# ScalarE's order in the second feed-forward cycle: next pass's first gelu in front of this pass's second-layer gelu

## What was changed

Two places in ScalarE's list of a stage. Ahead of the loop, the first gelu of pass 5 is split: its half 0 goes in front of the third gelu of pass 3, its half 1 stays behind the second gelu of pass 4. In the loop, for `p` from 5 to 8, the first gelu of pass `p + 1` goes in front of the second gelu of pass `p`. The instructions and what each waits for are the same; the other engines' lists are untouched.

```diff
                     gelu1(i, 4)
                     gelu2(i, 3)
                     straight_out(i, 3, 1)
+                    gelu1(i, 5, [0])
                     gelu3(i, 3)
                     gelu2(i, 4)
-                    gelu1(i, 5)
+                    gelu1(i, 5, [1])
                     for p in range(CHUNKS + 1, PASSES + 1):
                         if p - 2 < UPDATES:
                             tanh4(i, p - 2)
                         if p <= UPDATES:
                             gelu3(i, p - 1)
+                            gelu1(i, p + 1)
                             gelu2(i, p)
-                            gelu1(i, p + 1)
                         else:
                             if p + 1 < PASSES:
                                 gelu1(i, p + 1)
```

## What the kernel has to compute

```python
x = x + xattn(layernorm(x), ctx, ctx, mask, W_out, scale, log_C)     # 16 heads, 120 keys
x = x + ffn(layernorm(x))

def ffn(x):                                  # a "cycle" is one turn of this loop
    gf = global_net(x.mean(axis=1, keepdims=True))
    out = x
    for _ in range(3):
        h = gelu(out @ w1 + b1)              # 256 -> 256, the first gelu
        h = gelu(h @ w2 + b2)                # 256 -> 128, the second gelu
        h = gelu(h @ w3 + b3)                # 128 -> 64, the third gelu
        tf = sigmoid(h @ w4 + b4)            # 64 -> 1, by a tanh
        coupling = 0.1 + adaptive_range * (0.7 * gf + 0.3 * tf - 0.5) * 2.0
        out = out + coupling * twist(out)    # twist swaps and negates quarters of the features
    return out
```

## Where the time went without the edit

| | |
|---|---|
| measured time, median | 1058.44 us |
| profiled execution | 1058.27 us, its span 1056.4 us |
| granted TensorE clock, mean | 0.981 of full speed |
| TensorE busy | 974.1 us, 92% |
| ScalarE busy | 899.3 us, 85% |
| VectorE busy | 818.9 us, 78% |
| GpSimd busy | 604.4 us, 57% |
| chain that ended last | PE 46%, ACT 37%, issue 10%, POOL 3% |

### Profiler output for the unedited kernel

How to read it: one execution, slowest core, us unless ns; L and a number is a source line. 1 busy time by engine, 2 the same in 40 slices (tenths; PEclk the granted TensorE clock), 3 DMA queues, 4 the chain that set the end, 5 groups by cost and what they waited for, 6 DMA issues and landing times.

```text
span 1056.4 us, 21739 instructions
## 1 busy us (share of the span) xinstructions
PE 974.1 (92%) x7260; PEld 529.3 (50%) x7260; DVE 818.9 (78%) x1655; ACT 899.3 (85%) x1121; POOL 604.4 (57%) x1077
## 2 busy tenths in 40 slices
PE   5899999999999999999999999999999999997993
PEld 4556435564356544565445653556435654454432
DVE  3888785997869876887869978599786887687475
ACT  3899878997899978998789987899789997896575
POOL 3366715887069850898328980588706975087204
PEclk7999999999999999999999999999999999999897
DMA  5433001430023300332005310153002430021002
GB/s 119 89 60 60 6 2 31 118 89 1 2 69 91 78 1 1 90 92 57 2 1 119 89 30 1 30 119 90 0 2 70 94 75 1 1 49 38 11 1 80
DMA packets 191117, 51.70 MB, mean 49 GB/s; under 512 B 165920, under 2 KB 174624, under 8 KB 191008
## 3 DMA queue, kind: packets, MB, share of 16 engines
q1 hardware_dynamic: 191008, 50.31, 22.1%
HBM read 33.37 MB, written 16.78 MB: 47 GB/s over the span
## 4 chain that ended last, share of the span: by engine, by line
PE 46%; ACT 37%; issue 10%; POOL 3%; SPq 2%; DVE 1%; DMA 1%; ACTq 0%; POOLq 0%; DVEq 0%
ACT probs L939 17%; PE ps L1294 15%; ACT probs L945 13%; PE ps L1280 8%; PE ps L1264 6%; PE ps L1303 5%; ACT f_t L955 4%; PE ps L1184 4%; PE ps L1215 3%; PE ps L1200 2%; ACT h L997 1%; PE ps L1324 1%; ACT h L973 1%; PE ps L1334 1%; SPq L412 1%
## 5 line engine op out<-in xcount | busy, mean ns | idle before, releaser
L939 ACT ACTIVATE probs<-ps,u_scale 120x2048 f32<-120x2048 f32 x128 | 258.0, 2015 | 21.2 <-PE ps L1184 20.4
L945 ACT ACTIVATE probs<-probs,exp_bias,clip 120x2048 f32<-120x2048 f32 x128 | 275.6, 2153 | 0.1
L1294 PE MATMUL ps<-h,w 128*128 128x512 f32 x384 | 185.7, 606 | 9.9 <-ACT h L973 8.7
L1184 PE MATMUL ps<-q_t,k_t 32*120 32x256 f32 x2048 | 148.2, 403 | 26.7 <-ACT probs L939 25.9
L717 DVE STREAM_TRANSPOSE o_t<-ps 128x512 f32<-128x512 f32 x128 | 90.6, 708 | 71.5 <-PE ps L1200 71.2
L1215 PE MATMUL ps<-wo_t,of_t 128*128 128x256 f32 x512 | 143.5, 403 | 1.0 <-DVE xy L742 1.0
L498 POOL TENSOR_SCALAR tok_c<-tok_c,c_tok 128x32 f32<-128x32 f32 x8 | 2.3, 288 | 241.6 <-issue 241.6
L1200 PE MATMUL ps<-probs,va 120*32 120x256 f32 x2048 | 138.8, 389 | 1.3 <-ACT probs L945 1.3
L1184 PEld LDWEIGHTS ps<-q_t,k_t 32*120 32x120 f32 x2048 | 93.8, 179 | 63.8 <-issue 59.5
L1215 PEld LDWEIGHTS ps<-wo_t,of_t 128*128 128x128 f32 x512 | 86.9, 189 | 50.0 <-issue 41.7
L1294 PEld LDWEIGHTS ps<-h,w 128*128 128x128 f32 x384 | 67.5, 189 | 87.9 <-issue 58.4
(11 more groups left out here) (138 smaller groups left out, 1766.0 us busy)
## 6 DMA issues: line engine op xcount, KB each, us to landing
xy<-in_x_dram SPq DMA_DIRECT2D x64, 256.0 KB, 3.4
out_dram<-xy SPq DMA_DIRECT2D x64, 256.0 KB, 2.0
cbuf<-in_ctx_dram SPq DMA_DIRECT2D x64, 120.0 KB, 2.8
va<-in_ctx_dram SPq DMA_DIRECT2D x64, 120.0 KB, 3.6
tok_c<-coup SPq DMA_DIRECT2D x256, 0.5 KB, 2.0
move_v<-in_L_xattn_W_out_dram SPq DMA_DIRECT2D x1, 256.0 KB, 5.2
move_u<-in_L_ffn_cn_w_dram SPq DMA_DIRECT2D x1, 256.0 KB, 3.3
w<-in_L_ffn_cn_w_dram SPq DMA_DIRECT2D x1, 128.0 KB, 3.1
```

The lines of the kernel that those rows point to most:

```text
L939: eng.activation(probs[:, b % 2, n * HALF:(n + 1) * HALF, :].rearrange("k h q -> k (h q)"), banks(SCORE_BANK, 4)[0:KEYS, :], ACT.Tanh, sca ...
L945: eng.activation(p, p, ACT.Exp, scale=clip[0:KEYS, 0:1], bias=exp_bias[:, b:b + 1]).then_inc(s_exp, 1)
L1184: last = eng.matmul(banks(SCORE_BANK + r)[0:KEYS, odd * S:(odd + 1) * S], k_t[rows, b % 2, odd, n, :], q_t[rows, b % 2, n, :], start=True, ...
L1294: last = eng.matmul(banks(bank), w2[:, k, :], h1[:, p % 2, k, :], start=(k == 0), stop=(k == EK - 1))
```

## Measured

Change in run time: -0.23%.

The changed kernel takes 1056.64 us (median of 12 runs, 1055.61 to 1058.15), beside 1059.05 us for the kernel before (12 runs, 1057.30 to 1059.70). The ratio is 0.9977 with a 95% interval of 0.9969 to 0.9984: about 2.4 us faster, between 1.7 and 3.3 us. The profiled execution took 1056.83 us, its span is 1055.0 us, the granted clock 0.982.

What follows compares the result with a forecast made beforehand. It took TensorE, nearly gapless from pass 9 into the next attention scores, as the bound, so most stages keep 0.43 us. Eight stages gave 8 x 0.43 = 3.4 us, at most 5.2 us; forecast 1054.8 us, range 1052.8 to 1057.2.

Steps and rivals of the forecast that it cites:

- its own term: Product of pass 9 on TensorE: starts at about 283.2 instead of 283.64, 0.43 us kept per stage, 8 x 0.43 = 3.4 us.
- The class that it held most likely: Whole kernel: faster by over 0.2%, chance 0.78.
- The direction, and the place where the gain arises: TensorE ahead of the product of pass 9: 0.85 us idle disappears, nearly gapless from there into the next attention scores.
- The held-up second gelu: ScalarE, pass 7: behind the first gelu of pass 8, which meets its update, it begins near 279.3, half a microsecond late.
- begins about 0.65 us earlier, and VectorE's whole row of updates with it: Tanh of pass 3 on ScalarE, begun at 270.27 before, and VectorE's updates, begun at 270.98: both about 0.65 us earlier.
- The second part does not win by itself: New loop order on ScalarE: first gelu of pass 8 meets its update, so the second gelu starts half a microsecond late.
- The way to the other side: Second gelu's half microsecond adds up in passes 7 and 8: stages 0.1 us longer, 1059.2 us; slower by over 0.2%: 0.06.

## Looking back

### Why the prediction was right in direction and too high in size

The main cause of the 2.4 us: in each of the eight feed-forward stages TensorE no longer waits 0.85 us for the first gelu of pass 9, and gives most of that back by starting layer 3 of pass 7 late, 0.90 us of waiting for a second gelu that is held up on ScalarE. What remains, read in the second stage, is 0.26 us at the pass 9 product and 0.23 us at the end of the stage. Two runs show the two sides. With only the order at p = 8 swapped (first gelu of pass 9 in front of the second gelu of pass 8) and nothing else changed, the kernel took 1055.18 us, 0.9971 of the kernel before. With the whole change except that swap it took 1064.26 us, 1.0050.

The forecast was 1054.8 us, 3.6 us under the 1058.44 us that the kernel before had then; measured were 1056.64 us, 2.4 us under 1059.05 us, so 1.2 us of the distance is a gain that was too large and 0.6 us is the time of the kernel before in the later runs. The forecast lies 0.2 us below what its own term gives (1058.44 less 3.4 is 1055.0), and it says nothing of these 0.2 us. The class that it held most likely, faster by over 0.2%, came out by a narrow margin: 0.23%, with an interval from 0.16 to 0.31%.

- **The direction, and the place where the gain arises: right.** The prediction said that the wait ahead of the product of pass 9 disappears and that TensorE carries the rest into the next attention scores. It does: in the second stage, beside the kernel before, the start of this product and the length of the stage moved by the same amount to within 0.03 us with the whole change (-0.26 and -0.23 us), with only the first gelu of pass 5 split (-0.05 and -0.05), with only the new order in the loop (+0.21 and +0.24), with the whole change but the old order at p = 7, the second gelu of pass 7 in front of the first gelu of pass 8 (-0.92 and -0.89), and with the whole change but the old order at p = 8 (+0.66 and +0.67). Only with the order at p = 8 swapped and nothing else is part of it lost one product later (-0.92 and -0.50).
- **The held-up second gelu: right in mechanism.** The prediction said that the first gelu of pass 8 would meet its update and that the second gelu of pass 7 would start half a microsecond late. It is late by 0.76 us, a quarter of a microsecond more than forecast. That this is the cost, and not the updates themselves, is shown by the whole change with the old order at p = 7: the second gelu begins 0.77 us earlier, TensorE's 0.90 us disappear, and the kernel takes 1050.84 us, 0.9926 of the kernel before. ScalarE's own waiting is behind it: layer 2 of pass 7 is done at 278.52 us, and the second gelu begins only at 279.33, as it stands behind an instruction that waits 0.96 us for VectorE. The Trainium skill (TensorE: Matmul & The Clock Gate, opening table) calls ScalarE's queue strict first-in first-out; the trace agrees, as nothing passed that wait.
- **The size: the step that failed is "begins about 0.65 us earlier, and VectorE's whole row of updates with it".** The tanh of pass 3 did begin 0.62 us earlier. The updates began only 0.47 us earlier: VectorE had waited 0.60 us for that tanh, so no more was to be had, and it was still writing the previous chunk's `v_t` until 270.18 us, with the next instruction, which waits for these writes, at 270.31. The row of the kernel before had the ceiling of 0.60 us in it. The missing 0.18 us (0.65 less 0.47) goes straight down the path: the first gelu of pass 8, the second gelu of pass 7, layers 3, 2 and 4, the product of pass 9. So the term of 0.43 us per stage measured 0.26, the stage 0.23, and 8 x 0.43 = 3.4 us became 2.2 us by the sum of the eight stages (391.49 less 389.26), 2.4 us by the timed runs. Of these 2.2 us, seven stages have 0.15 to 0.30 us each, 1.60 us together, and the last one 0.63 us, of which 0.40 us is not the order itself: the last four matmuls of that stage took 1.01 us in the trace of the kernel before, where the granted clock was 0.80 over the last 3 us, and 0.61 us in both traces of the changed kernel, where it was 1.00.
- **"The second part does not win by itself": right, and more exactly a loss.** With only the new order in the loop the kernel took 1061.06 us (1.0027), with only the first gelu of pass 5 split 1058.26 us (0.9997). Together they give 0.9977. The split's 0.47 us matters only where a first gelu already waits for its update, and the new order makes such places.
- **The way to the other side, delays that add up over passes 7 and 8: did not come.** The second gelu of pass 8 is late too, by 0.66 us (282.20 us before, 282.66 after, plus the 0.20 us that this stage begins earlier), but TensorE has layer 4 and the product of pass 9 ready in front of the layer 3 that needs it, without a gap.

### What to carry to other kernels

When two pipelined passes share an in-order engine, decide the order pair by pair and not by a rule for the whole loop: of the four swaps here the last one (p = 8) was worth 0.90 us in the second stage (49.89 less 48.99) with the rest of the change in place and 0.50 us without it, the third one (p = 7) cost 0.66 us (48.99 less 48.33), and leaving that third one out made the kernel 0.9926 of its time before instead of 0.9977. Two things tell the two apart. At p = 7 the first gelu that is moved forward waits 0.96 us for its update; at p = 8 it waits for nothing with the rest of the change in place and 0.15 us without it. And the engine that reads the results wants them in another order: TensorE takes layer 3 of pass 7 in front of layer 2 of pass 8, and so needs the second gelu first, but layer 2 of pass 9 in front of layer 3 of pass 8, and so needs the first gelu first. The two swaps that were tried fit both reasons, and no run separates them. The orders at p = 5 and p = 6 were not tried alone, and in the trace of the whole change the swap at p = 6 costs nothing: layer 3 of pass 6 begins 0.08 us later, layer 2 of pass 7 behind it 0.03 us earlier. Before an instruction is moved forward, look at when its own input lands; if it would wait there, everything behind it on that engine waits with it. And when an event is moved earlier, the engine that waits for it can gain at most the idle time that its row shows; here it was 0.47 of 0.60 us.

### What the runs showed that was not expected

- Parts of one reordering are not additive: the sum over the eight stages moved by -1.0 us with only the first gelu of pass 5 split, by +1.8 us with only the new order in the loop, and by -2.2 us with both.
- The granted clock has a share in the sum. At the end of the last stage TensorE works in short bursts, with 0.57 us of waiting in front of each of the last two. TensorE timelines, of the kernel before and of the changed one:

```profile
1040.73 1.01 PE L1334 MATMUL ps<-w4rep,h 128*128 128x2 f32 x4 [0.57 <-ACT h L1009]
```

```profile
1039.77 0.61 PE L1335 MATMUL ps<-w4rep,h 128*128 128x2 f32 x4 [0.57 <-ACT h L1009]
```

Over the last 3 us of the stage the granted clock was 0.80 in the first, 1.00 in the second. With only the first gelu of pass 5 split it was 0.89, and these matmuls took 0.84 us. With one trace of the kernel before, it is open whether they are slow there in every run.
- Two traces of the same kernel differ by over 1 us in one place. Before the last stage TensorE waits 3.9 us for GpSimd, and the 12 layer-1 products behind that wait took 5.04 us in one trace of the changed kernel and 3.81 us in another. From the first to the second of these traces, TensorE timelines of the same kernel:

```profile
977.00 1.12 PE L1229 MATMUL ps<-ident,f_hat 128*128 128x128 f32 x4 [3.93 <-POOL f_hat L479]
977.91 5.04 PE L1281 MATMUL ps<-f_hl,w_hl 128*128 128x512 f16 x12
```

```profile
976.50 1.12 PE L1229 MATMUL ps<-ident,f_hat 128*128 128x128 f32 x4 [3.90 <-POOL f_hat L479]
977.41 3.81 PE L1281 MATMUL ps<-f_hl,w_hl 128*128 128x512 f16 x12
```

The granted clock tells why. Busy time by stretch, with the granted clock (PEclk) as the last column but two, in the first and in the second trace:

```profile
979.90:981.90 2.00, 2.00 (x6) 0.76 (x5) 0.75 (x1) 0.39 (x1) 0.00 (x0) 0.50 0.00 0
```

```profile
979.40:981.40 2.00, 2.00 (x12) 1.13 (x11) 0.82 (x2) 0.39 (x1) 0.00 (x0) 0.96 0.00 0
```

After the wait both run at 0.50, the 1.2 GHz level. About 2 us into the products the first is still there, with 6 matmuls in 2 us, while the second is back at the 2.4 GHz level for nearly all of the stretch, with 12. The Trainium skill (TensorE: Matmul & The Clock Gate, Part 1: The HAM clock gate) says that at the start of a kernel the number of matmuls at the slow level varies between runs of that kernel; these two traces show the same behind a wait near its end. For a change worth 2 us this is a reason to time many runs and to compare traces stage by stage, from a landmark inside the stage, rather than by their spans (1055.0 and 1053.3 us for the same kernel).
- A second such place lies ahead of the first stage, where all these kernels do the same work in the same order. The first tanh of that stage begins between 122.15 and 122.67 us in five of the eight traces, in which the granted clock between 33 and 45 us was 0.86. It begins at 123.33, 123.47 and 123.71 us in the other three (the whole change with the old order at p = 7, only the new order in the loop, the whole change with the old order at p = 8), where the clock was 0.76, 0.75 and 0.73. Why it was lower there is open. By their medians the last two of these kernels lose 2.5 and 6.0 us, by the sum of their stages 1.8 and 4.9 us; part of the difference may come from there, which is not shown.
